# Attention scores from high and low parts of queries and keys in one pass, first loads split, own positions for the edge pairs

## The chip, the core and the metric

The kernel runs on one core of a Trainium2 chip: TensorE (PE), VectorE (DVE), ScalarE (ACT), GpSimd (POOL) and the DMA queues that SP and ACT issue to. The metric is the device time in microseconds (us) of one execution, the median of the runs shown.

## The reference, cut to what matters

32 sequences of 128 tokens with 256 features go through two layers. The first is an attention with 16 heads of 16 dims over a context: queries and keys use the same weights `Wk` and bias `bk`.

```python
q = proj(query, Wk, bk); k = proj(key, Wk, bk); v = proj(values, Wv, bv)
scores = einsum('bhqd,bhkd->bhqk', q, k) / sqrt(dk)
scores_ = softmax(where(allow, scores, NEG))
distcum = cumsum(scores_); dist = sqrt(clip((total - distcum) * |i - j|, 0))
scores = scores * clip(exp(dist * gamma), 1e-05, 1e5)
attn = softmax(where(allow, scores, NEG)); out = attn @ v
```

It ends with an output projection, a layer norm, a feed-forward of width 1024 and another norm. The second layer is a Mamba block (input projection, convolution with four taps, decay scan, gate, output projection) and a cross attention with 8 heads of 32 dims.

## The kernel before

Sequences are worked in 16 pairs (`PAIR` = 2, `T2` = 256 tokens, `NP` = 16). A pair's work is cut into named steps, and the table `AT` gives each step a slot `t`. An iteration has 64 slots (`SLOTS`), a pair lives for up to four iterations (`LAGS` = 3), and in iteration `i` each engine issues, slot by slot, the steps of pairs `i`, `i-1`, `i-2` and `i-3` that stand at `t`, `t+64`, `t+128` and `t+192`. So the table is only an order, one for each engine; what holds the engines together are semaphores. Iterations 4 to 15 are a hardware loop, the others are written out. `LAST` gives the last two pairs other slots for their cross attention, where it may use four PSUM banks in place of the one bank `cross`.

First-layer attention has eight units of four heads in a pair (`UA` = 8, `unit`). `qp` and `kp` project queries and keys into the banks `scores0` and `scores1`. ACT (`q`) scales and writes the queries to `q0` in two versions, in each of which the rows of every other head of 16 rows are zero (`half16`); `spread_q` copies them within SBUF by four transfers into `q0m`, which holds for every head a full 128-row operand with zeros outside that head. DVE (`k`) adds the bias into `k0`. A `score` unit is a mask matmul in bf16 and four float32 matmuls 128x128x128, one for a head. Then come `max1` (DVE), `take` and `exp1` (ACT), `scan` (DVE), `dist` (POOL), `log`, `root`, `eff` (ACT), `dec`, `max2` (DVE), `less2` (POOL), `turn` (PE), `exp2` (ACT), `av` (PE). `scores` has two banks, so unit `u` waits for `take` and `exp1` of unit `u-2`.

The up projection of the feed-forward already works with values split into a high and a low part of type float32r (`w_hi`, `w_lo`, `bT_hi`, `bT_lo`), three products each.

SP loads in this order, in each iteration: `xT` and `cT`, then the four transfers of `spread_q` once `q_ready` is there, then `cTc`, `xin`, and the store of the oldest pair. At the start PE waits for all of `LOADS_A` and for the small set-up steps of DVE before its first matmul.

## Time and profile before

| what | value |
|---|---|
| median of 3 runs | 1447.97 us (1447.95 to 1455.27) |
| the profiled execution | 1455.2 us, its span 1453.4 us |
| PE busy | 1305.7 us, 90% of the span |
| ACT busy | 1180.7 us, 81% |
| DVE busy | 1120.2 us, 77% |
| POOL busy | 479.6 us, 33% |
| mean granted TensorE clock | 0.964 of full |
| DMA | 54.00 MB, 37 GB/s in the mean |

The span runs from the first to the last instruction. Busy times are of instructions as the profiler saw them; matmuls overlap in the pipeline, so what one costs in a stream is the distance from its start to that of the next. PEld is the loading of weights beside PE. The granted clock is the share of full speed that TensorE was given.

### The profile page before, as it was taken

What the parts mean: (1) busy time and instruction counts of PE and PEld (TensorE: products, weight loads), DVE (VectorE), ACT (ScalarE), POOL (GpSimd) and SP (SyncE); (2) the same over time, 40 slices, a digit from 0 to 9 for tenths busy, and PEclk for the clock granted to TensorE, in tenths of its full rate; (3) what the DMA queues carried; (4) which work ended last, traced back from release to release, by engine and by line L of the source; (5) the groups of instructions that cost most, each with busy time, mean ns of one, the idle gap of its engine ahead of it and who ended that gap; (6) DMA issues with size and microseconds to landing.
All of it is one profiled execution on the core that took longest, in us unless ns stands there. A gap on an engine that the chain in (4) does not pass through costs nothing.

```text
span 1453.4 us, 26218 instructions
## 1 busy us (share of the span) xinstructions
PE 1305.7 (90%) x8384; PEld 1155.0 (79%) x8384; DVE 1120.2 (77%) x2155; ACT 1180.7 (81%) x2949; POOL 479.6 (33%) x387
## 2 busy tenths in 40 slices
PE   3668789999999999999999999999999999999776
PEld 2657687988889798888979798887979888887665
DVE  1857897969697887969798796969789796968362
ACT  2758888989798998979898898979898897986353
POOL 3335242423324142424425242333414242431000
PEclk8779999999999999999999999999999999999888
DMA  8010201010100101010010101010010101000000
GB/s 235 15 37 2 73 1 30 30 52 30 51 29 22 58 22 29 29 51 29 26 53 22 29 36 43 29 51 29 22 58 22 29 29 51 29 15 30 15 30 15
DMA packets 32921, 54.00 MB, mean 37 GB/s; under 512 B 5104, under 2 KB 23024, under 8 KB 30576
## 3 DMA queue, kind: packets, MB, share of 16 engines
q1 hardware_dynamic: 29872, 36.06, 8.6%
q10 hardware_dynamic: 3008, 17.43, 3.2%
q8 instruction: 21, 0.34, 0.1%
q14 instruction: 20, 0.16, 0.0%
HBM read 40.76 MB, written 4.33 MB: 31 GB/s over the span
## 4 chain that ended last, share of the span: by engine, by line
PE 58%; DVE 20%; ACT 7%; issue 7%; DMA 3%; SPq 2%; POOL 1%; DVEq 0%; ACTq 0%; POOLq 0%
PE mamba L1057 8%; PE ffn L1169 8%; PE attn_out L1139 6%; PE cross L1057 6%; PE scores L1119 5%; PE ffn L1057 4%; PE scores L1057 4%; DMA q0m<-q 3%; PE mamba L1215 3%; PE turned L1090 3%; PE cross L1290 2%; PE cross L1276 2%; ACT q L563 2%; DVE m L843 2%; DVE decay_all L953 2%
## 5 line engine op out<-in xcount | busy, mean ns | idle before, releaser
L489 POOL TENSOR_TENSOR dec<-e,distg 128x512 f32<-128x512 f32 x128 | 161.0, 1258 | 593.1 <-DVE e L848 440.1
L478 POOL TENSOR_TENSOR dec<-dec,m 128x512 f32<-128x512 f32 x128 | 160.5, 1254 | 209.1 <-DVE m L863 209.1
L587 ACT ACTIVATE dec<-dec,tiny_c,rz 128x128 f32<-128x128 f32 x512 | 212.8, 509 | 7.5 <-POOL dec L489 5.9
L937 DVE SCALAR_TENSOR_TENSOR acc<-mamba,convw,acc 128x254 f32<-128x254 f32 (+2 forms) x288 | 115.4, 469 | 72.2 <-ACT acc L648 72.2
L848 DVE TENSOR_TENSOR_SCAN e<-keep,e 128x516 f32<-128x516 f32 x128 | 162.4, 1269 | 1.4 <-ACT e L578 1.0
L578 ACT ACTIVATE e<-scores,m 128x128 f32<-128x128 f32 x512 | 146.4, 382 | 20.9 <-DVE m L843 20.9
L1119 PEld LDWEIGHTS scores<-k,q0m 128*128 128x128 f32 x1024 | 144.1, 203 | 10.1 <-issue 4.6
L1119 PE MATMUL scores<-k,q0m 128*128 128x128 f32 x1024 | 143.1, 286 | 0.0
L1139 PEld LDWEIGHTS attn_out<-v,e 128*128 128x128 f32 x1024 | 130.5, 197 | 13.5 <-ACT e L601 6.5
L1139 PE MATMUL attn_out<-v,e 128*128 128x102 f32 x1024 | 137.4, 278 | 3.7 <-ACT e L601 3.6
L1169 PE MATMUL ffn<-w,hT 128*128 128x256 f32 x512 | 116.9, 381 | 0.0
L843 DVE TENSOR_REDUCE m<-scores 128x4 f32<-128x512 f32 x128 | 87.3, 682 | 29.8 <-PE scores L1119 28.5
L857 DVE SCALAR_TENSOR_TENSOR dec<-dec,sc 128x512 f32<-128x512 f32 x128 | 102.7, 802 | 9.7 <-ACT dec L596 9.6
L601 ACT ACTIVATE e<-turned 128x512 f32<-128x512 f32 x128 | 75.6, 591 | 41.5 <-PE turned L1090 41.5
L1090 PE MATMUL turned<-ident,dec 128*128 128x128 f32 x512 | 82.9, 287 | 28.1 <-POOL dec L478 28.0
L1169 PEld LDWEIGHTS ffn<-w,hT 128*128 128x128 f32 x512 | 95.9, 190 | 13.9
L863 DVE TENSOR_REDUCE m<-dec 128x4 f32<-128x512 f32 x128 | 87.8, 686 | 5.5
L1090 PEld LDWEIGHTS turned<-ident,dec 128*128 128x128 f32 x512 | 62.6, 148 | 35.6 <-issue 30.7
L1057 PE MATMUL mamba<-xnT,win 128*128 128x256 f32 x384 | 88.9, 381 | 0.7 <-ACT xnT L634 0.7
L953 DVE TENSOR_TENSOR_SCAN decay_all<-decay_all,eye 128x512 f32<-128x512 f32 x64 | 85.5, 1360 | 2.7 <-DMA decay_all<-decay_d 2.7
L596 ACT ACTIVATE dec<-dec 128x512 f32<-128x512 f32 x128 | 80.7, 631 | 4.1
L592 ACT ACTIVATE dec<-dec 128x512 f32<-128x512 f32 x128 | 81.1, 633 | 2.8
(219 smaller groups left out, 3310.9 us busy)
## 6 DMA issues: line engine op xcount, KB each, us to landing
decay_all<-decay_d ACTq DMA_DIRECT2D x16, 1024.0 KB, 4.5
q0m<-q SPq DMA_DIRECT2D x60, 128.0 KB, 2.4
xT<-in_xT SPq DMA_DIRECT2D x16, 256.0 KB, 2.6
cT<-in_cR SPq DMA_DIRECT2D x16, 256.0 KB, 2.8
xin<-in_x SPq DMA_DIRECT2D x16, 256.0 KB, 2.7
cTc<-in_cT SPq DMA_DIRECT2D x16, 256.0 KB, 2.7
out<-co SPq DMA_DIRECT2D x16, 256.0 KB, 2.2
win<-in_win SPq DMA_DIRECT2D x1, 1288.0 KB
```

The source lines that it names most:

```text
L478: V.tensor_tensor(out_, in_, m.unsqueeze(2).broadcast_to([P, 4, P]), ALU.subtract).then_inc(done.sem, 1)
L489: V.tensor_tensor(d, e0[:, u % 2, :, 0:P], heads(distg[:, u % 4, :]), ALU.mult).then_inc(distanced.sem, 1)
L578: last = S.activation(e0[:, u % 2, n_, 1:P + 1], scores[u % 2][:, n_ * P:(n_ + 1) * P], ACT.Exp, bias=m1[:, u % 2, n_:n_ + 1])
L587: last = S.activation(part, part, ACT.Ln, bias=tiny_c[:], scale=rz[:, u % 2, n_:n_ + 1])
L843: V.tensor_reduce(m1[:, u % 2, :], heads(scores[u % 2][:]), AX, ALU.max, negate=True).then_inc(maxed.sem, 1)
L848: V.tensor_tensor_scan(e, keep[:], e, 0.0, ALU.mult, ALU.add).then_inc(cumulated.sem, 1)
L937: V.scalar_tensor_tensor(o, x_[:, :, 0:P - back], convw[:, m, k:k + 1], o, ALU.mult, ALU.add).then_inc(tap_done.sem, 1)
L1057: last = M.matmul(out_, w, x_, start=(n_ == 0), stop=(n_ == len(terms) - 1))
L1090: last = M.transpose(bank_[:, n_ * P:(n_ + 1) * P], src[:, n_ * P:(n_ + 1) * P], ident[:])
L1119: last = M.matmul(scores[u % 2][:, n_ * P:(n_ + 1) * P], q0m[:, n_ // 2, 2 * j + n_ % 2, b * P:(b + 1) * P], k0[:, n_ // 2, b * P:(b + 1) ...
L1139: last = M.matmul(attn_out[:, at_:at_ + WIDE0 * (DH0 + 1)], e1[:, u % 2, n_ * P:(n_ + 1) * P], v0[:, b, hd:hd + WIDE0, :].rearrange("q n d ...
L1169: last = M.matmul(ffn[:, b * D:(b + 1) * D], hT[:, k, b * P:(b + 1) * P], w2[:, k, :], start=(k == 0), stop=(k == FM - 1))
```

## The change

Queries and keys are each written as two parts: ACT rounds projection plus bias to float32r (`q_hi`, `k_hi`), DVE writes the rest (`q_lo`, `k_lo`). The scale 1/sqrt(16) goes into `wk0` and `bk0` at the start, as the root of it in each, and the columns of `wk0` are reordered by dimension. The parts are stored to DRAM (`q_d`, `k_d`) and loaded again so that a head's 16 dims times the four products of parts fill 64 rows: `qs` has rows (chunk, part, dim) twice over, `ks` the two parts side by side, with zeros in the 64 rows of the other chunk. One matmul then gives two heads: weights `qs` for head `i` of both chunks, moving `ks` of 2x128 columns. A unit has two such matmuls instead of four.

`q0` and `k0` now lie in the tile `hT` of the feed-forward, `xb` in `xin`; relu steps wait for the stores of the next pair (`after`). The first loads are `xT`, `wk0`, `bk0`, `cT`, and PE's first matmul waits for those and for the scaling of `wk0` (`wk_ready`); three of the other loads (`EARLY`) go before the first spread, the rest behind it. The set-up of the gammas and of constants moves into slots 9 and 10 of the first iteration. All slots of `AT` are new, `LAST` is gone, and `EDGE` gives slots of their own to the first pair (key 0) and the last two (-2 and -1). The functions `at` and `unit` take the pair for that; elsewhere the diff only adds this argument.

```diff
-    "qp": 1, "q": 3, "kp": 2, "k": 3, "vp": 21, "v": 24, "score": 5, "max1": 6, "take": 14, "exp1": 12, "scan": 14,
...
-    "turn3": ("score3", [3, 5, 6, 8]), "exp3": ("score3", [4, 6, 8, 9]), "av3": ("score3", [5, 7, 9, 10]),
-    "co": ("score3", [6, 8, 10, 11]),
...
-        q0 = sb("q0", [P, KC, 2, T2])
-        q0m = sb("q0m", [P, KC, 8, T2])
-        k0 = sb("k0", [P, KC, T2])
+        qs = sb("qs", [P, H0 // 2, T2])
+        ks = sb("ks", [P, KC, H0 // 2, T2])
+        q_d = nc.dram_tensor("q_d", [KC, 2, P, T2], F32).ap()
+        k_d = nc.dram_tensor("k_d", [KC, 2, P, T2], F32).ap()
...
+        xb = xin
...
+        q0 = hT[:, 0:2 * KC, :].rearrange("q (c x) t -> q c x t", x=2)
+        k0 = hT[:, 2 * KC:4 * KC, :].rearrange("q (c x) t -> q c x t", x=2)
...
+        def own(name, p):
+
+            return EDGE.get(p if p == 0 else p - NP, {}).get(name) if isinstance(p, int) else None
+
+        def at(t, name, p):
+            slots = own(name, p)
+            return t == (slots[0] if slots else AT[name])
...
+        def unit(t, name, p, n=UA, stride=US):
+            slots = own(name, p)
+            if slots:
+                return slots.index(t) if t in slots else None
...
+        LOADS_W = [(wk0[:], a["wk0"]), (bk0[:], a["bk0"])]
...
         LOADS = [
-            (wo0[:], a["wo0"]), (raw_w1[0], a["w1"][:, 0, :]), (raw_w1[1], a["w1"][:, 1, :]),
+            (raw_w1[0], a["w1"][:, 0, :]), (raw_w1[1], a["w1"][:, 1, :]), (w2[:], a["w2"]), (wo0[:], a["wo0"]),
...
-        def spread_q(queue, p):
-
-            queue.wait_ge(q_ready.sem, q_ready.at(p, 1))
-            for j in range(4):
-                queue.dma_start(q0m[32 * j:32 * (j + 1), :, 2 * j:2 * j + 2, :],
-                                q0[32 * j:32 * (j + 1), :, :, :]).then_inc(q_spread.sem, 16)
...
+        EARLY = 3
...
-                eng.dma_start(xT[:], xT_d[:, :, bass.ts(p, T2)]).then_inc(a_loaded.sem, 16)
...
+                if isinstance(p, int) and p == 0:
+                    for dst, src in LOADS_W:
+                        eng.dma_start(dst, src).then_inc(loaded_w.sem, 16)
+                eng.dma_start(cT[:], cR_d[:, :, bass.ts(p, T2)]).then_inc(cT_loaded.sem, 16)
...
+            q_rows = q_d.rearrange("c x (r i) t -> (c x r) (i t)", r=DH0)
+            k_rows = k_d.rearrange("c x (r i) t -> c r x (i t)", r=DH0)
+
+            def spread(p):
+
+                eng.wait_ge(q_lo.sem, q_lo.at(p, 1))
+                eng.dma_start(q_d.rearrange("c x q t -> q c x t"), q0).then_inc(q_out.sem, 16)
+                eng.wait_ge(k_lo.sem, k_lo.at(p, 1))
+                eng.dma_start(k_d.rearrange("c x q t -> q c x t"), k0).then_inc(k_out.sem, 16)
+                eng.wait_ge(q_out.sem, q_out.at(p, 16))
+                eng.dma_start(qs[:].rearrange("q i t -> q (i t)"),
+                              q_rows.unsqueeze(1).broadcast_to([4 * DH0, 2, 8 * T2])).then_inc(q_spread.sem, 16)
+                eng.wait_ge(k_out.sem, k_out.at(p, 16))
+                for e in range(KC):
+                    for half in range(2):
+                        at_ = 64 * e + 32 * half
+                        eng.dma_start(ks[at_:at_ + 32, e, :, :].rearrange("q i t -> q (i t)"),
+                                      k_rows[e, :, :, :]).then_inc(k_spread.sem, 16)
             def load_x(p, first):
                 if not first:
-                    eng.wait_ge(xb_ready.sem, xb_ready.at(p - 1, 1))
+                    eng.wait_ge(s1_done.sem, s1_done.at(p - 1, 1))
...
+            for dst, src in LOADS[:EARLY]:
                 eng.dma_start(dst, src).then_inc(loaded.sem, 16)
+            eng.wait_ge(set_up.sem, 1)
             for i in range(LAGS + 1):
                 if i:
                     eng.wait_ge(v_proj.sem, v_proj.at(i - 1, 1))
                     load_a(i)
-                    spread_q(eng, i)
+                spread(i)
+                if i == 0:
+                    for dst, src in LOADS[EARLY:]:
+                        eng.dma_start(dst, src).then_inc(loaded.sem, 16)
+                if i >= 1:
+                    load_x(i - 1, i == 1)
                 if i >= 2:
                     load_c(i - 2, i == 2)
-                load_x(i, i == 0)
                 if i >= LAGS:
...
+                load_x(i - 1, False)
                 load_c(i - 2, False)
-                load_x(i, False)
...
+            def set_up_gamma():
...
+                if at(t, "q", p):
                     act.wait_ge(q_proj.sem, q_proj.at(p, 1))
-                    act.wait_ge(q_spread.sem, q_spread.at(p, 0))
+                    act.wait_ge(down_done.sem, down_done.at(p - 1, 0))
                     for c in range(KC):
-                        for par in range(2):
-                            last = S.activation(q0[:, c, par, :], scores[0][:, c * T2:(c + 1) * T2], ACT.Identity,
-                                                bias=qb0[:, c, par:par + 1], scale=half16[:, par:par + 1])
-                    last.then_inc(q_ready.sem, 1)
-                    if isinstance(p, int) and p == 0:
-                        spread_q(act, p)
-                u = unit(t, "take")
+                        last = S.activation(q0[:, c, 0, :].bitcast(F32R), scores[0][:, c * T2:(c + 1) * T2], ACT.Identity,
+                                            bias=bk0[:, c:c + 1])
...
+                if at(t, "k", p):
+                    act.wait_ge(k_proj.sem, k_proj.at(p, 1))
+                    act.wait_ge(down_done.sem, down_done.at(p - 1, 0))
+                    for c in range(KC):
+                        last = S.activation(k0[:, c, 0, :].bitcast(F32R), scores[1][:, c * T2:(c + 1) * T2], ACT.Identity,
+                                            bias=bk0[:, c:c + 1])
...
+                        if n == 0:
+                            act.wait_ge(q_out.sem, q_out.at(after(p), 16))
+                        else:
+                            act.wait_ge(k_out.sem, k_out.at(after(p), 16))
...
+            dve.wait_ge(loaded_w.sem, W_LOADED)
+            V.tensor_scalar(wk0[:].rearrange("q c n -> q (c n)"), wk0[:].rearrange("q c n -> q (c n)"), ROOT, None,
+                            ALU.mult).then_inc(wk_ready.sem, 1)
+            V.tensor_scalar(bk0[:], bk0[:], ROOT, None, ALU.mult).then_inc(wk_ready.sem, 1)
...
+                if at(t, "ql", p):
+                    dve.wait_ge(q_hi.sem, q_hi.at(p, 1))
                     for c in range(KC):
-                        last = V.tensor_scalar(k0[:, c, :], scores[1][:, c * T2:(c + 1) * T2], bk0[:, c:c + 1], None, ALU.add)
-                    last.then_inc(k_ready.sem, 1)
-                if at(t, "v"):
+                        last = V.scalar_tensor_tensor(q0[:, c, 1, :].bitcast(F32R), scores[0][:, c * T2:(c + 1) * T2],
+                                                      bk0[:, c:c + 1], q0[:, c, 0, :], ALU.add, ALU.subtract)
+                    last.then_inc(q_lo.sem, 1)
+                if at(t, "kl", p):
+                    dve.wait_ge(k_hi.sem, k_hi.at(p, 1))
+                    for c in range(KC):
+                        last = V.scalar_tensor_tensor(k0[:, c, 1, :].bitcast(F32R), scores[1][:, c * T2:(c + 1) * T2],
+                                                      bk0[:, c:c + 1], k0[:, c, 0, :], ALU.add, ALU.subtract)
+                    last.then_inc(k_lo.sem, 1)
...
-            pe.wait_ge(loaded_a.sem, A_LOADED)
-            pe.wait_ge(set_up.sem, SETUP_A)
+            pe.wait_ge(wk_ready.sem, 2)
...
+                        pe.wait_ge(q_lo.sem, q_lo.at(p, 1))
+                    elif u == 1:
+                        pe.wait_ge(k_lo.sem, k_lo.at(p, 1))
...
-                    for n_ in range(4):
-                        last = M.matmul(scores[u % 2][:, n_ * P:(n_ + 1) * P],
-                                        q0m[:, n_ // 2, 2 * j + n_ % 2, b * P:(b + 1) * P],
-                                        k0[:, n_ // 2, b * P:(b + 1) * P], start=False, stop=n_ == 3)
+                    if u == 0:
+                        pe.wait_ge(q_spread.sem, q_spread.at(p, 16))
+                        pe.wait_ge(k_spread.sem, k_spread.at(p, 64))
+                    for n_ in range(2):
+                        last = M.matmul(scores[u % 2][:].rearrange("q (c n k) -> q c n k", c=KC, n=2)[:, :, n_, :],
+                                        qs[:, 2 * j + n_, b * P:(b + 1) * P].bitcast(F32R),
+                                        ks[:, :, 2 * j + n_, b * P:(b + 1) * P].bitcast(F32R), start=False, stop=n_ == 1)
                     last.then_inc(scored.sem, 1)
...
+    by_dim = np.arange(D).reshape(KC, 8, DH0).transpose(0, 2, 1).reshape(-1)
+    d["wk0"] = chunked(arr("L0_xattn_Wk").T[:, by_dim])
+    d["bk0"] = column(arr("L0_xattn_bk")[by_dim])
```

How it moves PE's work between the key projection and the first score of a pair, in the hardware loop. Before:

```order
L1057 MATMUL scores<-xT,wk 128x256 x4
L1057 MATMUL scores<-cT,wk 128x256 x4
L1083 MATMUL cross<-ident,co 128x128 x4
...
L1139 MATMUL attn_out<-v,e 128x102 x4
L1083 MATMUL ffn<-ident,s 128x128 x4
L1057 MATMUL cross<-xh3T,wq 128x256 x4
...
L1057 MATMUL mamba<-xnT,win 128x256 x8
...
L1090 MATMUL turned<-ident,dec 128x128 x4
...
L1115 MATMUL scores<-later_b,ident_b 128x512
L1119 MATMUL scores<-k,q0m 128x128 x4
```

`scores<-cT,wk` is the key projection, `cross<-ident,co` and `ffn<-ident,s` are transposes, `turned<-ident,dec` the heads' transposes of a unit. In the changed kernel the query projection opens the loop, and behind the key projection stand:

```order
L1172 MATMUL scores<-xT,wk 128x256 x4
...
L1262 MATMUL attn_out<-v,e 128x102 x4
L1172 MATMUL scores<-cT,wk 128x256 x4
...
L1344 MATMUL mamba<-ident,y 128x128 x4
...
L1205 MATMUL turned<-ident,dec 128x128 x4
...
L1172 MATMUL cross<-cTc,wk 128x256 x4
L1262 MATMUL attn_out<-v,e 128x102 x4
L1172 MATMUL mamba<-wout,dtx 128x256 x8
L1198 MATMUL ffn<-ident,s 128x128 x4
```

and, after one more `turned` group:

```order
L1172 MATMUL cross<-wv,cTc 128x256 x4
L1172 MATMUL mamba<-xnT,win 128x256 x4
L1198 MATMUL cross<-ident,co 128x128 x4
...
L1172 MATMUL cross<-xh3T,wq 128x256 x4
...
L1205 MATMUL turned<-ident,dec 128x128 x4
...
L1235 MATMUL scores<-later_b,ident_b 128x512
...
L1242 MATMUL scores<-ks,qs 128x2x128 x2
L1172 MATMUL mamba<-xnT,win 128x256 x4
```

More of PE's work of other pairs now stands between the projection and the first score: the Mamba output projection, both cross projections and half of the convolution's input. The order of SP in the loop, before:

```order
L402 DMA xT<-in_xT 128x2x256
L403 DMA cT<-in_cR 128x2x256
...
L390 DMA q0m<-q 32x2x512 x4
...
L413 DMA cTc<-in_cT 128x2x256
...
L408 DMA xin<-in_x 128x512
```

and now:

```order
L466 DMA xT<-in_xT 128x2x256
L470 DMA cT<-in_cR 128x2x256
...
L478 DMA q_d<-hT 128x4x256
L480 DMA k_d<-hT 128x4x256
...
L482 DMA qs<-q_d 128x1x2048
L488 DMA ks<-k_d 32x1x2048 x4
...
L494 DMA xin<-in_x 128x512
...
L499 DMA cTc<-in_cT 128x2x256
...
L503 DMA out<-co 128x2x256
```

Two stores and five loads take the place of four transfers, and `xin` and `cTc` come behind them.

## Rows read from the trace of the kernel before

**Rows 1.** Windows by stage: PE, PEld, DVE, ACT, POOL busy, granted clock, DMA share, GB/s
```profile
17.04:88.75 71.71, 41.02 (x209) 37.59 (x209) 42.83 (x64) 41.50 (x101) 20.75 (x17) 0.69 0.25 79
88.75:150.70 61.95, 48.58 (x306) 43.30 (x305) 42.05 (x71) 46.48 (x117) 24.01 (x21) 0.94 0.08 22
...
310.50:1221.16 910.66, 869.45 (x5743) 775.02 (x5742) 756.26 (x1463) 806.38 (x2025) 322.48 (x253) 0.99 0.11 35
1221.16:1453.40 232.24, 194.32 (x1171) 165.74 (x1169) 143.35 (x296) 144.39 (x357) 40.31 (x31) 0.92 0.08 25
...
0.00:20.00 20.00, 5.12 (x16) 4.01 (x16) 2.49 (x11) 3.87 (x8) 12.49 (x19) 1.00 0.85 224
...
835.70:837.70 2.00, 2.00 (x10) 1.84 (x9) 1.97 (x4) 2.00 (x7) 1.15 (x1) 0.57 0.53 172
```

**Rows 2.** Waits of PE from 400 to 1200 us: in total, times, longest
```profile
PE cross L1272 <- DVE co L1013: 19.7, 10, 2.0
PE scores L1115 <- DMA q0m<-q: 11.6, 9, 1.3
```

**Rows 3.** Timeline of PE, one score unit: start us, us, what
```profile
814.68 0.38 PE L1115 MATMUL scores<-later_b,ident_b 128*128 128x512 bf16 x1
814.89 1.05 PE L1119 MATMUL scores<-k,q0m 128*128 128x128 f32 x8
815.78 1.89 PE L1057 MATMUL mamba<-xnT,win 128*128 128x256 f32 x8
```

**Rows 4.** Timeline of PE, an up projection and what follows it
```profile
842.43 0.37 PE L1057 MATMUL ffn<-bT_hi,w_hi 128*128 128x256 f32 x1
...
843.90 0.39 PE L1115 MATMUL scores<-later_b,ident_b 128*128 128x512 bf16 x1
```

**Rows 5.** Timeline of PE, groups of the kinds that stand in the cover
```profile
866.70 0.60 PE L1090 MATMUL turned<-ident,dec 128*128 128x128 f32 x4
867.14 1.89 PE L1057 MATMUL cross<-wo,xh3T 128*128 128x256 f32 x8
868.87 0.60 PE L1221 MATMUL mamba<-ident,y 128*128 128x128 f32 x4
869.30 1.03 PE L1139 MATMUL attn_out<-v,e 128*128 128x102 f32 x8
870.17 3.70 PE L1057 MATMUL mamba<-wout,dtx 128*128 128x256 f32 x16
```

**Rows 6.** Timeline of ACT and DVE: query and key evictions, `h`
```profile
888.33 1.93 ACT L563 ACTIVATE q<-scores,qb,half 128x256 f32<-128x256 f32 x4
...
873.91 0.88 DVE L987 SCALAR_TENSOR_TENSOR h<-mamba,ssq,resid 128x256 f32<-128x256 f32 x2 [1.51 <-PE mamba L1057]
...
887.62 0.87 DVE L832 TENSOR_SCALAR k<-scores,bk 128x256 f32<-128x256 f32 x2
```

**Rows 7.** DMA issues: KB each, median us to landing; four issues of SP
```profile
decay_all<-decay_d ACTq DMA_DIRECT2D x16, 1024.0 KB, 4.5
q0m<-q SPq DMA_DIRECT2D x60, 128.0 KB, 2.4
...
out<-co SPq DMA_DIRECT2D x16, 256.0 KB, 2.2
...
wk<-in_wk SPq DMA_DIRECT2D x2, 256.0 KB, 3.9
...
807.10 2.57 SPq L390 DMA_DIRECT2D q0m<-q  x4
```

**Rows 8.** Timeline of PE at the start: first projection, first score
```profile
11.91 3.40 PE L1057 MATMUL scores<-xT,wk 128*128 128x256 f32 x8 [11.91 <-DVE qb L778]
...
28.13 0.61 PE L1115 MATMUL scores<-later_b,ident_b 128*128 128x512 bf16 x1 [11.09 <-DMA q0m<-q]
```

**Rows 9.** Timeline of PE, a wait and the score unit soon after
```profile
833.04 0.39 PE L1272 MATMUL cross<-padmask,ident_b 128*128 128x512 bf16 x1 [1.98 <-DVE co L1013]
...
835.55 1.92 PE L1119 MATMUL scores<-k,q0m 128*128 128x128 f32 x8
```

More of the change, by code:

```diff
@@ L336, in unit3 @@
         def unit3(t, name, p):
-            if ends(p) and name in LAST:
-                ref, offsets = LAST[name]
-                return offsets.index(t - AT[ref]) if t - AT[ref] in offsets else None
-            return unit(t, name, UC, US3)
-        def once3(t, name, p):
-            return unit3(t, name, p) == 0
+            return unit(t, name, p, UC, US3)
         def bank3(p, v):
@@ L363, in build @@
         raw_b2 = y[:, 1, 0:D]
+        LOADS_W = [(wk0[:], a["wk0"]), (bk0[:], a["bk0"])]
         LOADS_A = [
[L366 to L367 removed]
+            (wv0[:], a["wv0"]), (bv_r[:], rows(a["bv0"], D)),
+            (gam[:], rows(a["gammas"], H0)), (later[:], a["later"]),
             (ident[:], a["ident"]), (dist[:], a["dist"]),
@@ L483, in attention @@
             def attention(t, p):
-                u = unit(t, "dist")
+                u = unit(t, "dist", p)
                 if u is not None:
@@ L580, in attention @@
                     last.then_inc(exp1.sem, 1)
-                u = unit(t, "log")
+                u = unit(t, "log", p)
                 if u is not None:
@@ L588, in attention @@
                     last.then_inc(log_d.sem, 1)
-                u = unit(t, "root")
+                u = unit(t, "root", p)
                 if u is not None:
@@ L769, in parts, with set_up_consts @@
                 step(V.tensor_tensor(to[1][:, at_, 0:width], raw, to[0][:, at_, 0:width].bitcast(F32), ALU.subtract))
-            step(V.tensor_scalar(gam[:], gam[:], 0.0, None, ALU.max))
-            step(V.tensor_tensor(gam[:], gam[:], gabs[:], ALU.add))
-            step(V.tensor_tensor(gam2[:], gam[:], gam[:], ALU.mult))
-            step(V.tensor_copy(ident_b[:], ident[:]))
-            step(V.tensor_copy(later_b[:], later[:]))
-            for c in range(KC):
-                for par in range(2):
-                    step(V.tensor_tensor(qb0[:, c, par:par + 1], bk0[:, c:c + 1], half16[:, par:par + 1], ALU.mult))
-            assert n[0] == SETUP_A, n
+            def set_up_consts():
+                dve.wait_ge(loaded_a.sem, A_LOADED)
+                dve.wait_ge(set_up.sem, 4)
+                step(V.tensor_scalar(gam[:], gam[:], 0.0, None, ALU.max))
+                step(V.tensor_tensor(gam[:], gam[:], gabs[:], ALU.add))
+                step(V.tensor_tensor(gam2[:], gam[:], gam[:], ALU.mult))
+                step(V.tensor_copy(ident_b[:], ident[:]))
+                step(V.tensor_copy(later_b[:], later[:]))
+                assert n[0] == SETUP_A, n
             def set_up_inputs():
@@ L838, in attention @@
                                     ALU.add).then_inc(v_ready.sem, 1)
-                u = unit(t, "max1")
+                u = unit(t, "max1", p)
                 if u is not None:
@@ L853, in attention @@
                     V.reciprocal(rz[:, u % 2, :], e0[:, u % 2, :, P]).then_inc(recip1.sem, 1)
-                u = unit(t, "dec")
+                u = unit(t, "dec", p)
                 if u is not None:
@@ L858, in attention @@
                                            ALU.max, ALU.mult).then_inc(decayed.sem, 1)
-                u = unit(t, "max2")
+                u = unit(t, "max2", p)
                 if u is not None:
@@ L887, in ffn_ @@
                 for n in (1, 3):
-                    if at(t, f"relu{n}"):
+                    if at(t, f"relu{n}", p):
                         dve.wait_ge(up_done.sem, up_done.at(p, n + 1))
+                        if n == 1:
+                            dve.wait_ge(q_out.sem, q_out.at(after(p), 16))
+                        else:
+                            dve.wait_ge(k_out.sem, k_out.at(after(p), 16))
                         for c in range(2):
@@ L1127, in attention @@
                     turn_heads(turned, dec0[:, u % 2, :]).then_inc(turned2.sem, 1)
-                u = unit(t, "av")
+                u = unit(t, "av", p)
                 if u is not None:
@@ L1164, in ffn_ @@
                 for b in range(PAIR):
-                    if at(t, f"down{b}"):
+                    if at(t, f"down{b}", p):
                         pe.wait_ge(relu_a.sem, relu_a.at(p, 2))
```

283 lines of the change are left out of this document (146 added, 137 removed), and 83 rows, old and new, of tables (AT, EDGE, LAST).

## The prediction

> **What bounds the kernel now.** I read the windows first, with the borders put where the queue issues each pair's spread of queries: that is the rhythm of the program. In the steady stretch, eleven iterations take 910.66 us, so 82.79 each, and in one of them PE is busy 79.04 us (869.45 / 11), ACT 73.31, DVE 68.75, POOL 29.3 [rows 1]. PE fills 95% of the period, so the period is PE's stream and 3.75 us of idle time. The waits of PE say what that idle time is: over 800 us (9.7 iterations) it waited 19.7 us for `co` before a cross score and 11.6 us for the transfer into `q0m`, about 2.0 and 1.2 an iteration; the sum of the others is small [rows 2]. Nothing else is near PE but ACT, and that is near: 89% of the period. A reader should keep both numbers, since what is taken from PE can be had only down to ACT's 73.3.
>
> The edges are another regime. From the first scores to the second pair's spread (17.04 to 88.75) PE is busy 41 of 71.7 us at a granted clock of 0.69, a mix of TensorE's levels of 1.2 and 2.4 GHz; the last 232 us hold 194 us of PE [rows 1]. There chains of dependent steps set the time.
>
> **The change part by part.** *Score matmuls.* One unit now takes 1.10 us of PE in the steady part: the mask matmul starts at 814.68, the products at 814.89, the next group at 815.78, so 0.21 and 0.89 us [rows 3]. The four products are recorded as eight, each float32 one twice. The change puts two matmuls of 256 moving columns on the bit type of the up projection in their place. There twelve such matmuls, each with its own weights, start at 842.43 and the group behind them at 843.90: 1.47 us, 0.12 each [rows 4]. So 0.89 becomes 0.25, 0.64 less in a unit and 5.2 less in the eight units of a pair. The other bound is the float32 price for the same 256 columns, 1.73 / 4 = 0.43 each [rows 5]: 0.87 for two, a gain of nothing. I take 0.12, since type, columns and weights are the same; a moving operand in two pieces of 128 is all that differs.
>
> The Trainium skill (TensorE: Matmul & The Clock Gate, LDWEIGHTS) gives 107 ns for a weight load of 128 columns and says that the spacing in a stream comes from load and matmul together. Were the two of them in series here, an estimate by that page is 0.21 us a matmul, 0.43 for two, and a gain of 3.7 instead of 5.2 a pair. The up rows, with 0.12 for both, speak for the overlap.
>
> *Evictions.* Before, ACT wrote queries in four pieces (1.93 us) and DVE keys in two (0.87) [rows 6]. Now ACT writes two high pieces of each, again four, and DVE two low pieces of each. DVE's subtract of 128x256 from PSUM costs what `h` does, 0.88 for two [rows 6]; so ACT is unchanged and DVE gets 0.9 us, 69.6 in all. That is hidden under PE while DVE has 8 us to spare.
>
> *The spread.* Before, four transfers of 128 KB within SBUF. Now 512 KB out for each of queries and keys, then 1 MB back for queries and four of 256 KB for keys: 3 MB a pair. The nearest rows: `out`, a 256 KB store, lands in 2.2 us, a 1 MB load in 8 KB rows (`decay_all`) in 4.5, one `q0m` in 2.4 [rows 7]. The key path is the late one: key projection, ACT's high pieces, DVE's low pieces, store, load, score. ACT's keys stand behind `e<-turned`, which waits for the transposes after the key projection: two PE groups of 0.44, the exponential (taken at 0.6) and half of ACT's 1.93, about 3 with some waiting; DVE 0.9; the store about 3.5 with the query load beside it; four issues of 0.64 (2.57 for the four of today) and a landing of 2.5 to 3 [rows 7]. Sum: about 13 us. The new order gives PE this cover between the key projection and the first score: six groups of four transposes at 0.44, two `attn_out` groups at 0.87, four projections at 1.73 and one double one of 3.46, 14.8 us in all [rows 5]. So I charge no wait beyond the 1.2 that was there. Bounds of this cost: nothing, or, at the 224 GB/s of the first 20 us [rows 1], 13.4 us for 3 MB, less what the query half hides (1.5 MB, 6.7), plus two latencies of 2.2 and 2.5 and the 4 us of engines: 15.4 to 22, a wait of 0.6 to 7. On SP the load of `xin` and `cTc` now stand behind the spread. `xin` reaches POOL about 10 us after the low keys, when POOL's next work is the first `dist`, which needs the first score: hidden. With `xb` in `xin` and `q0`, `k0` in `hT`, the added waits are for a sum half an iteration old and for stores some 30 us old: nothing.
>
> *The period.* PE 79.0 - 5.2 = 73.8, ACT 73.3. Two engines level with each other in a fixed order will idle a bit more than one alone: I take 4.0 instead of 3.75, so 77.8, 5.0 less. Bounds: 75.3 (the waits for `co` and `q0m` gone too) and 80.3 (half of the gain lost to ACT and the wait for the spread).
>
> *The start.* PE's first matmul waits 11.91 us for all of the first loads and DVE's small steps, and the first score waits 11.09 us for its transfer, which lay behind the weights in the queues [rows 8]. Now three loads come first; with the landing of 3.9 us that `wk` has today [rows 7], and one DVE step, projection starts at about 7, five us sooner. Then the new, longer spread runs with only 3.3 MB of loads ahead of it, some 14 us at 224 GB/s, and ends at 22 to 26 instead of 28.1. I take 4 us. The other loads now end near 42 us; their users stand at slot 32 and later of the first pair, hidden as I read it.
>
> *Own positions.* They move no work out, only its order. Where chains bind (first pair 71.7 us, last stretch 232 us with 38 idle on PE [rows 1]) a better order may give some us and a worse one take them: I take 3 at the start, 5 at the end, and 0 to 15 as bounds.
>
> **The sum.** Start -4 and -3. Second and third pair (62 us for the second [rows 1]; the latency of the longer spread is half open there): -1 and -3. Twelve periods from the fourth spread to the last, -5.0 each: -60. The last pair's own units: -5, drain -5. Together -81. The profiled execution took 1455.2 us with a span of 1453.4; it lies 7.2 over the median of the three runs (1447.97), so the sum is taken from both: 1374 for such an execution, 1367 for a median one. I predict 1367.
>
> **The rivals.**
> A (0.50), the above: 1350 to 1385.
> B (0.20), ACT becomes the bound: it has 73.3 us in fixed order, with waits for DVE and PE in between. For it: ACT is 89% busy now and would be 94%. Against it: much of its busy time stands in stretches that can move. Period 80 to 81, 2 to 3 less: 1447.97 - 30 - 17 = 1390 to 1412.
> C (0.18), the new order also removes the waits for `co` and `q0m` (3.2 us an iteration) and shortens the edges by more. Against it: with 73.3 on ACT, 75.5 is about the floor. Period 75.5 to 76.3: 1320 to 1350.
> D (0.07), the spread is late in each iteration. PE then waits for `k_spread`, and with it everything on PE behind the first score, ACT's next exponentials and POOL. It decides once the wait is over 5.2 + 1.2, that is a key path of over 21 us against the cover of 14.8. It also costs clock: after a wait of 1.98 us at 833.04 the granted clock over 835.70 to 837.70 was 0.57, and eight score products took 1.92 instead of 1.05 [rows 1, 3, 9], 1 us more. At 9 us of wait: (9 - 6.4 + 1) x 15 = 54 us slower, less 15 at the edges: 1487. Against it: the rows of [rows 7]. The Trainium skill (DMA: Bandwidth & Descriptors, Anatomy of one DMA) speaks for it: completion can take surprisingly long where the write goes to HBM, as both new stores do. The store of `out`, also to HBM, lands in 2.2 us, so the trace does not bear that out.
> E (0.05), the matmuls do not get cheaper, because the split operand streams like a float32 one: periods as now, edges -12: 1436, just faster.
>
> **Numbers.** A measurement of this kernel tells 0.5% from no change. Faster by more: A, B, C and most of E, 0.91; within 0.5%: 0.03; slower: most of D, 0.06. The range leaves out D, E and the end of C: 1330 to 1408.
>
> **What would show it.** Two new score matmuls within 0.25 us behind the mask matmul; PE near 74 and ACT near 73 us busy in a period of 77 to 78.5; waits of PE before the first score under 2 us; first projection near 7 us, first score near 24. I am wrong if PE idles over 6 us a period, if the wait for `ks` or `qs` leads PE's waits, or if PE's clock falls in each iteration.

## The result, and the profile after

The changed kernel takes 1384.98 us (median of 4 runs, 1383.69 to 1388.63), the kernel before 1450.48 us beside it (4 runs, 1447.95 to 1455.27): a ratio of 0.9549, interval [0.9514, 0.9584]. Forecast were 1367 us and a range of 1330 to 1408. The profiled execution took 1388.63 us with a span of 1386.8, to be set against the profiled one of before, with its span of 1453.4.

I read the windows again with the borders at the issue of each pair's query spread, now the store into `q_d`. The first row holds eleven iterations, as in [rows 1]; the second is the end. Columns as there.

```profile
290.17:1155.10 864.93, 813.98 (x5215) 707.60 (x5215) 753.73 (x1487) 785.59 (x2025) 336.82 (x254) 1.00 0.22 70
1155.10:1386.80 231.70, 196.75 (x1189) 165.78 (x1188) 152.21 (x314) 152.03 (x382) 46.17 (x37) 0.97 0.11 38
```

An iteration takes 864.93 / 11 = 78.63 us instead of 82.79: 4.16 less, where 5.0 were forecast. PE is busy 74.0 (79.04 before, 5.04 less), ACT 71.4, DVE 68.5. PE's idle time grew from 3.75 to 4.63.

PE's timeline around one score unit, the answer to [rows 3]:

```profile
781.45 0.38 PE L1235 MATMUL scores<-later_b,ident_b 128*128 128x512 bf16 x1
781.47 0.59 PE L1242 MATMUL scores<-ks,qs 128*128 128x256 f32 x2
781.90 0.60 PE L1205 MATMUL cross<-ident,sc 128*128 128x128 f32 x4
```

From the mask matmul to the next group there are 0.45 us instead of 1.10. Less the 0.21 of the mask, the two products take 0.24, as the up projection's rows had said [rows 4].

PE's waits from 400 to 1200 us, the answer to [rows 2] (engine, what waits, for whom: us in total, times, longest us). The transfer is nearly gone from the list, and waits for POOL, ACT and DVE have come in its place:

```profile
PE turned L1205 <- POOL dec L571: 14.6, 11, 1.4
PE cross L1205 <- ACT sc L822: 14.3, 20, 1.1
PE cross L1395 <- DVE co L1128: 9.9, 21, 0.6
PE ffn L1198 <- DVE s L925: 7.5, 11, 0.8
...
PE scores L1242 <- DMA ks<-k_d: 0.6, 3, 0.2
```

The spread in one iteration, from the timeline of SP, and the DMA issues (KB each, median us to landing; [rows 7] before):

```profile
840.67 0.37 SPq L478 DMA_DIRECT2D q_d<-hT  x1
843.12 0.36 SPq L480 DMA_DIRECT2D k_d<-hT  x1
843.62 0.57 SPq L482 DMA_DIRECT2D qs<-q_d  x1
846.23 2.48 SPq L488 DMA_DIRECT2D ks<-k_d  x4
```

```profile
qs<-q_d SPq DMA_DIRECT2D x16, 1024.0 KB, 5.7
ks<-k_d SPq DMA_DIRECT2D x64, 256.0 KB, 5.3
...
k_d<-hT SPq DMA_DIRECT2D x16, 512.0 KB, 3.1
```

The store and the four issues cost what was forecast (3.1 and 2.5), the landing 5.3 instead of 2.5 to 3. So the key path, from the end of the key projection to the last landing, is about 15.6 us instead of 13. PE's cover (its work between the key projection and the first score) is as long, and PE waits 0.2 us at most in the steady part.

The start, PE's timeline (answers to [rows 8]): projection at 6.98 as forecast (7), but the first product at 27.14, not 24.

```profile
6.98 3.78 PE L1172 MATMUL scores<-xT,wk 128*128 128x256 f32 x8 [6.98 <-DVE bk L862]
...
27.14 0.77 PE L1242 MATMUL scores<-ks,qs 128*128 128x256 f32 x2 [10.13 <-DMA ks<-k_d]
```

Taken from first product to first product of the pairs, the 66.6 us between the two spans divide so: start 1.4, first pair 2.7, second 3.3, third a loss of 0.6, twelve periods 50.3, last pair and drain 9.5.

### The profile page after: what moved, and what is told of

It is laid out like the page before. It is cut to its first block, busy times and chain, and to the rows that moved or that the text cites. A ratio compares the mean times of both kernels' runs of the same rounds, so it can differ in the third digit from the quotient of the medians.

```text
span 1386.8 us, 24897 instructions
## 1 busy us (share of the span) xinstructions
PE 1233.0 (89%) x7616; PEld 1063.2 (77%) x7616; DVE 1123.8 (81%) x2185; ACT 1153.3 (83%) x2949; POOL 500.3 (36%) x387
## 4 chain that ended last, share of the span: by engine, by line
PE 57%; DVE 14%; issue 10%; DMA 7%; POOL 6%; ACT 4%; SPq 2%; DVEq 0%; POOLq 0%; ACTq 0%
PE mamba L1172 9%; PE ffn L1292 7%; PE cross L1172 5%; PE ffn L1172 5%; PE attn_out L1262 5%; PE mamba L1338 4%; DMA ks<-k_d 4%; PE scores L1172 3%; PE turned L1205 3%; PE cross L1413 3%; PE cross L1399 3%; POOL dec L571 3%; DVE e L959 2%; DVE acc L1052 2%; DMA k_d<-hT 2%
## 5 line engine op out<-in xcount | busy, mean ns | idle before, releaser
L582 POOL TENSOR_TENSOR dec<-e,distg 128x512 f32<-128x512 f32 x128 | 165.6, 1294 | 383.1 <-DVE e L959 294.1
L571 POOL TENSOR_TENSOR dec<-dec,m 128x512 f32<-128x512 f32 x128 | 143.3, 1119 | 239.1 <-DVE m L974 239.1
L675 ACT ACTIVATE e<-scores,m 128x128 f32<-128x128 f32 x512 | 150.4, 416 | 0.0
L1262 PE MATMUL attn_out<-v,e 128*128 128x102 f32 x1024 | 140.6, 282 | 3.9 <-ACT e L698 3.7
L968 DVE SCALAR_TENSOR_TENSOR dec<-dec,sc 128x512 f32<-128x512 f32 x128 | 107.6, 840 | 28.3 <-ACT dec L693 28.0
L669 ACT ACTIVATE sc<-scores 128x512 f32<-128x512 f32 x128 | 78.8, 615 | 33.3 <-DVE m L954 33.3
L1172 PE MATMUL mamba<-xnT,win 128*128 128x256 f32 x384 | 93.5, 388 | 0.7 <-ACT xnT L735 0.7
L1242 PE MATMUL scores<-ks,qs 128*128 128x256 f32 x256 | 78.2, 389 | 16.5 <-DMA ks<-k_d 16.3
L689 ACT ACTIVATE dec<-dec 128x512 f32<-128x512 f32 x128 | 83.1, 649 | 1.3
L693 ACT ACTIVATE dec<-dec 128x512 f32<-128x512 f32 x128 | 82.1, 642 | 1.7
L613 POOL TENSOR_TENSOR ez<-zc,ez 128x512 f32<-128x512 f32 x32 | 49.0, 1531 | 95.0 <-ACT ez L775 95.0
```

The source lines that it names most:

```text
L571: V.tensor_tensor(out_, in_, m.unsqueeze(2).broadcast_to([P, 4, P]), ALU.subtract).then_inc(done.sem, 1)
L582: V.tensor_tensor(d, e0[:, u % 2, :, 0:P], heads(distg[:, u % 4, :]), ALU.mult).then_inc(distanced.sem, 1)
L675: last = S.activation(e0[:, u % 2, n_, 1:P + 1], scores[u % 2][:, n_ * P:(n_ + 1) * P], ACT.Exp, bias=m1[:, u % 2, n_:n_ + 1])
L968: V.scalar_tensor_tensor(dec0[:, u % 2, :], dec0[:, u % 2, :], 1e-5, sc0[:, u % 4, :], ALU.max, ALU.mult).then_inc(decayed.sem, 1)
L1172: last = M.matmul(out_, w, x_, start=(n_ == 0), stop=(n_ == len(terms) - 1))
L1262: last = M.matmul(attn_out[:, at_:at_ + WIDE0 * (DH0 + 1)], e1[:, u % 2, n_ * P:(n_ + 1) * P], v0[:, b, hd:hd + WIDE0, :].rearrange("q n d ...
```

## The experiments

Ratios are to the kernel before, run beside each; the changed kernel has 0.9549. Periods are the windows over the same eleven iterations of each profile, divided by 11; each is of one profiled execution, and single iterations can be over 1 us longer than the rest, so that 0.1 or 0.2 us of period are at the edge of what they tell. The question after the result: TensorE was relieved of 5.04 us and only 4.16 came; is TensorE's stream still what sets the period?

**The products alone (a_fp32).**

```diff
-                                        qs[:, 2 * j + n_, b * P:(b + 1) * P].bitcast(F32R),
-                                        ks[:, :, 2 * j + n_, b * P:(b + 1) * P].bitcast(F32R), start=False, stop=n_ == 1)
+                                        qs[:, 2 * j + n_, b * P:(b + 1) * P],
+                                        ks[:, :, 2 * j + n_, b * P:(b + 1) * P], start=False, stop=n_ == 1)
```

> The changed kernel with its 16 score products in plain float32 instead of the single-pass reading; nothing else differs. Theory T (the products were the gain, TensorE's stream sets the period): TensorE gets back about 5 us a pair, so the steady period goes from 78.6 to 83 to 84 us and the time from 1385 to about 1450 (12 periods of 5 and the ends). Rival R (ScalarE, VectorE or the spread sets the period, TensorE has slack): less than half of the 5 us shows, period under 81.2, time under 1418.

Measured: 1433.75 us, ratio 0.9861 [0.9844, 0.9878]. So the cheaper products, beside the rest of the change, are worth 49 us between the medians, and the rest of the change some 1.4% of the kernel before. The window of its eleven iterations:

```profile
301.49:1196.94 895.45, 860.39 (x5391) 751.31 (x5391) 759.63 (x1487) 792.52 (x2025) 335.81 (x254) 1.00 0.22 68
```

TensorE gets back 4.22 us a pair (860.39 / 11 = 78.22) in busy time. The distances between starts say more: 0.86 us for the two products of a unit in the rows below, against 0.24, is 5.0 for eight units; why busy time, whose ends are modelled, shows less was not followed up. The period gets back only 2.77 (81.40). That lies between the two theories: more than half, well short of all. The chain of waits says which half. In one iteration of each, its rows of score products are these (start us, us, what), first in this kernel, then in the changed one:

```profile
803.35 1.13 PE scores L1242 x4
810.15 0.86 PE scores L1242 x4
838.90 0.86 PE scores L1242 x4
844.43 0.86 PE scores L1242 x4
853.44 0.86 PE scores L1242 x4
```

```profile
775.62 0.39 PE scores L1242 x2
781.82 0.24 PE scores L1242 x2
809.97 0.24 PE scores L1242 x2
815.11 0.23 PE scores L1242 x2
823.66 0.23 PE scores L1242 x2
```

Five of the eight units lie on the chain. Their 4.57 us became 1.33, and all of PE's pieces on the chain, summed over five iterations, went from 54.4 to 51.6 us each: 2.8, the period's own difference. The other three units of the changed kernel start at 786.66, 793.25 and 799.66, while the chain runs over VectorE and GpSimd, from 784.95 to 805.63: there PE has time to give.

The Trainium skill (FP8 and Floating Point Precision, TensorE Precision Notes) gives true float32 four passes through the array. The rows agree in direction: such a product costs 0.86 / 2 = 0.43 us here, 3.6 times the 0.12 of the bit type, weight load included.

**Relief of one engine at a time.** Each leaves out a part that the reference has, so that one engine has less to do. (In a_nomask the first product opens the bank in the mask's place.)

```diff
# a_nomask
-                    M.matmul(scores[u % 2][:].rearrange("q (n k) -> q n k", n=4), ident_b[:],
-                             later_b[:].unsqueeze(1).broadcast_to([P, 4, P]), start=True, stop=False)
# a_act
-                    S.activation(dec0[:, u % 2, :], dec0[:, u % 2, :], ACT.Exp, scale=-1.0).then_inc(effect.sem, 1)
+                    S.activation(dec0[:, u % 2, 0:P], dec0[:, u % 2, 0:P], ACT.Exp, scale=-1.0).then_inc(effect.sem, 1)
# a_dve
-                    V.scalar_tensor_tensor(dec0[:, u % 2, :], dec0[:, u % 2, :], 1e-5, sc0[:, u % 4, :],
+                    V.scalar_tensor_tensor(dec0[:, u % 2, 0:P], dec0[:, u % 2, 0:P], 1e-5, sc0[:, u % 4, 0:P],
```

> The changed kernel without the 8 mask products of a pair (the mask is left out of the self-attention scores): 1.7 us less TensorE work a pair, all else equal. Theory T (TensorE's stream sets the period): period 1.2 to 1.7 us shorter, time 15 to 22 us under the changed kernel's. Rival R1 (ScalarE at 71.4 with its waits sets it) or R2 (the spread path sets it): under 0.4 us of period, time within 5 us.

> The changed kernel with the third activation of a unit (the last exponential of the decay) on 128 of its 512 columns, so that the decay of three of four heads stays at the step before: about 2.6 us less ScalarE work a pair. After the run without mask products (TensorE 1.46 us a pair shorter, period only 0.17 shorter) TensorE no longer sets the period alone. Theory A (ScalarE with its waits sets it now): period 1.5 to 2.6 us shorter, 76.0 to 77.1, time 1352 to 1367. Rival P (the chain of dependent steps through all engines, or the spread, sets it): 0.8 us or less, time over 1375.

> The changed kernel with VectorE's decay multiplication of a unit on 128 of 512 columns, so that three of four heads go on without their scores: about 3 us less VectorE work a pair. Theory A (ScalarE sets the period): under 0.5 us of period, time within 8 us of the changed kernel. Rival V (VectorE at 68.5 us with its waits sets it): period 1.5 to 3 us shorter, time 1349 to 1367. Rival P (the chain of dependent steps within a unit sets it): in between, about 0.4 us a unit on the path.

> The changed kernel with two reliefs at once: without the mask products (the mask is left out of the self-attention scores; 1.5 us less TensorE a pair) and with the third activation on 128 of 512 columns (2.3 us less ScalarE a pair). Alone they shortened the period by 0.17 and by nothing. Theory L (level schedule: TensorE's order and ScalarE's order form two rings of nearly the same length, each of which holds the period when the other is relieved): together 0.9 to 1.5 us of period, 77.1 to 77.7, time 1367 to 1375. Rival F (something that neither relief touches sets the period, a transfer, the cross-attention's chain through one bank, or VectorE): as alone, 78.3 or more, time 1380 or more.

> The two reliefs and VectorE's decay multiplication on 128 of 512 columns as well (2.2 us less VectorE a pair; the decay and score of three of four heads are left as they stand). Theory L (three level engines): period 76.5 to 77.2, 1.4 to 2.1 under the changed kernel's 78.6, time 1358 to 1368. Theory L2 (two of the three are level, TensorE and VectorE): most of it here and nearly nothing in the run with two reliefs. Rival F: 78.2 or more even now, time 1378 or more.

| run | taken from an iteration, us | period | median us | ratio |
|---|---|---|---|---|
| changed kernel | | 78.63 | 1384.98 | 0.9549 [0.9514, 0.9584] |
| a_nomask | PE 1.46 | 78.46 | 1384.52 | 0.9530 [0.9513, 0.9547] |
| a_act | ACT 2.28 | 78.75 | 1385.89 | 0.9538 [0.9513, 0.9563] |
| a_dve | DVE 2.20 | 78.45 | 1382.79 | 0.9518 [0.9492, 0.9544] |
| a_two (first two) | PE 1.35, ACT 2.24 | 78.54 | 1384.46 | 0.9524 [0.9507, 0.9541] |
| a_three (all) | PE 1.50, ACT 2.10, DVE 1.92 | 78.01 | 1372.33 | 0.9445 [0.9424, 0.9466] |

The window of a_three:

```profile
284.58:1142.70 858.12, 797.49 (x5127) 696.20 (x5127) 732.60 (x1487) 762.49 (x2025) 326.79 (x254) 1.00 0.23 71
```

Every theory that named one engine fell, mine of TensorE first: 1.46 us less of it brought 0.17. ScalarE does not set the period, nor does VectorE alone: in a_dve one iteration took 79.85 us and the other ten 78.31 in the mean, 0.3 less than in the changed kernel. What a_act's rival P said, a chain of dependent steps through several engines, is what is left. "Two level rings" of TensorE and ScalarE fell as well, since both reliefs together did no more than one (rival F's condition). All three brought 0.62 of period and 12.7 us of time, which lies between theory L and rival F. The third relief, of VectorE, adds 0.53 to the first two, more than it brought alone; that is the sign of L2 (TensorE and VectorE level), though smaller than L2 asked for, and TensorE and VectorE relieved without ScalarE was not run. The chains that ended last show more, here of the changed kernel and of a_nomask (shares of the span by engine):

```profile
PE 57%; DVE 14%; issue 10%; DMA 7%; POOL 6%; ACT 4%; SPq 2%; DVEq 0%; POOLq 0%; ACTq 0%
```

```profile
PE 43%; ACT 22%; DVE 14%; issue 10%; DMA 6%; POOL 3%; SPq 2%; DVEq 0%; ACTq 0%; POOLq 0%
```

In the changed kernel five mask products of 0.21 or 0.22 us stand on the chain of an iteration, 1.1 us together. Without them the chain leaves PE for ACT in a part of most iterations and is 0.17 us shorter: a second chain of nearly the same length lay beside the first. A stretch over POOL is on the chain in all eleven iterations of the changed kernel, of a_act, a_two and a_three, and in ten of a_dve, but in only three of a_nomask, and there the period is as short. In the changed kernel it is this, from the chain of waits:

```profile
795.29 0.61 DVE m L974
...
795.97 1.04 POOL dec L571
797.00 1.42 POOL x1b L595
...
798.56 1.98 issue
800.54 1.19 POOL dec L582
801.73 2.30 issue
...
804.06 1.43 POOL dec L571
...
805.63 0.41 PE turned L1205 x2
```

POOL has the two `x1b` operations (1.47 and 2.08 us) between a unit's `less2` and the next `dist`, and PE waits at 805.63 for what follows. But the "issue" of 2.30 is no time of POOL's own. The timelines of POOL and DVE show what stands there:

```profile
804.06 1.42 POOL L571 TENSOR_TENSOR dec<-dec,m 128x512 f32<-128x512 f32 x1 [2.34 <-DVE m L974]
```

```profile
800.71 1.57 DVE L968 SCALAR_TENSOR_TENSOR dec<-dec,sc 128x512 f32<-128x512 f32 x1
802.20 1.21 DVE L1068 TENSOR_TENSOR_SCAN decay_all<-decay_all,eye 128x512 f32<-128x512 f32 x1
803.33 0.65 DVE L974 TENSOR_REDUCE m<-dec 128x4 f32<-128x512 f32 x1
```

So POOL waits for VectorE, which works in its own order: the decay multiplication, a scan of the Mamba step, then the maximum that `less2` needs. The multiplication is what a_dve and a_three relieve, yet in a_three it took 1.17 us there on a quarter of the columns, beside POOL's `dist` (0.26 at 784.67, with POOL idle), and VectorE then waited 0.67 for the transfer into `decay_all`:

```profile
791.11 1.17 DVE L968 SCALAR_TENSOR_TENSOR dec<-dec,sc 128x128 f32<-128x128 f32 x1
792.94 1.22 DVE L1068 TENSOR_TENSOR_SCAN decay_all<-decay_all,eye 128x512 f32<-128x512 f32 x1 [0.67 <-DMA decay_all<-decay_d]
```

The chain of a_three has the same steps from 785.69 to 796.39, 10.7 us against 10.3. So the relief of VectorE gave nothing here. That this stretch over POOL and VectorE is why the other reliefs brought so little is argued from the rows, and a_nomask speaks against it as the only reason; I did not try a kernel with `x1b` or the scan elsewhere.

**The mask in the kernel before (b_nomask).** The same edit in the old kernel.

> The kernel before without its 8 mask products a pair (the mask is left out of the self-attention scores; about 1.7 us less TensorE a pair). Theory T (before the change TensorE, 79.0 busy beside 73.3 for ScalarE, held the period by itself): period 1.2 to 1.7 us shorter than 82.8, time 1430 to 1437. Rival F (the old order was held by other rings too, so that the gain of the change came from the new order): under 0.5 us of period, time 1446 or more.

Measured: 1450.77 us, ratio 0.9987 [0.9973, 1.0001], period 908.15 / 11 = 82.56 against 82.79. PE was busy 0.80 us an iteration less (860.64 / 11), half of what was meant, so this is a weak dose. It still speaks for rival F: the old period was no pure stream of PE either. A pure stream of PE was the premise of the prediction.

**The order (a_oldtable, a_noedge).**

```diff
# a_oldtable: the old AT, with "ql": 4, "kl": 4, "xb": 69, old set-up slots; both: no own positions
+EDGE = {}
```

> The changed kernel with the general positions of the kernel before (two added for the low parts, the residual load's addition at 69, the set-up steps at their old slots) and no own positions; the single-pass products and the spread stay. Theory D (the new order is what hides the spread): the first score stands about 3 slots behind the key projection again, while the key path takes 15.6 us; TensorE waits 8 to 12 us in each pair and the steady period is 86 to 91 us, time 1490 to 1570. Rival R (the order matters little): period 78.6 to 80, time as without own positions.

> The changed kernel with an empty table of own positions, so that the first and the last two pairs use the general positions. Theory T (own positions work only at the ends): the steady period stays at 78.6 within 0.3, the start is up to 3 us and the end 5 to 20 us longer (the last pairs' cross-attention units fall back to a stride of 9 slots): 1393 to 1408. Rival R (the own positions give the time at the ends almost nothing): under 1392.

The old order: 1621.38 us, ratio 1.1169 [1.1135, 1.1202], period 92.79. PE at the first score of an iteration, and windows of that iteration (the third column from the end is the granted clock):

```profile
904.39 0.80 PE L1175 MATMUL scores<-ks,qs 128*128 128x256 f32 x2 [9.38 <-DMA ks<-k_d]
```

```profile
891.41:905.00 13.59, 4.21 (x22) 3.35 (x21) 3.51 (x9) 5.07 (x10) 0.00 (x0) 0.77 0.89 270
905.00:940.00 35.00, 31.51 (x182) 26.08 (x182) 31.21 (x62) 30.62 (x80) 8.83 (x7) 0.89 0.08 30
940.00:984.00 44.00, 42.58 (x277) 38.76 (x274) 35.08 (x66) 37.32 (x96) 20.78 (x16) 1.00 0.06 18
```

Theory D held, and its price was too low. From 400 to 1200 us PE waited 9 times for `ks`, 89.4 us together, 9.9 each. On top PE was busy 857.09 / 11 = 77.9 us an iteration instead of 74.0 for the same work, at a mean clock of 0.93. 9.9 and 3.9 are 13.8 of the 14.2 us between this period and the changed kernel's.

Without own positions: 1419.54 us, ratio 0.9764 [0.9747, 0.9780], outside of both forecasts. Its three windows are start, steady part, end:

```profile
0.00:298.20 298.20, 222.59 (x1214) 189.29 (x1215) 216.77 (x388) 216.23 (x544) 115.05 (x98) 0.85 0.28 88
298.20:1165.33 867.13, 813.87 (x5216) 707.40 (x5215) 753.24 (x1487) 786.59 (x2025) 336.88 (x254) 1.00 0.23 70
1165.33:1419.00 253.67, 208.55 (x1189) 173.15 (x1188) 152.86 (x314) 152.16 (x382) 48.81 (x37) 0.90 0.11 35
```

Against 290.17, 864.93 and 231.70 these are 8.0, 2.2 and 22.0 us more. The period stays (78.83); the own positions are worth 8 us at the start and 22 at the end. At the end PE is busy 12 us longer for the same matmuls, its mean clock 0.90 instead of 0.97. This compares with the general positions at the ends, not with the old `LAST`.

**The spread (a_ks2, a_kshalf).** Once longer, once shorter. What a_kshalf leaves out is not what its expectation says: rows 0 to 31 of a chunk in `ks` already hold both parts of the keys and face the high part of the queries; the second half is the same 32 rows once more, for the low part of the queries. So the products with the queries' low part go, and the loads are two instead of four as stated.

```diff
# a_ks2, behind the four key loads; PE then waits for 128
+                eng.wait_ge(k_spread.sem, k_spread.at(p, 64))
+                for e in range(KC):
+                    ...
# a_kshalf; PE then waits for 32
-                    for half in range(2):
+                    for half in range(1):
```

> The changed kernel with the four key loads of a pair issued a second time behind the landing of the first, so that the key spread ends some 7 us later. Theory S (the spread lands just as TensorE comes for it, with 0.2 us to spare): TensorE waits about 7 us more before each pair's first score, period 84 to 86, time 1450 to 1475. Rival A (ScalarE sets the period and TensorE has 4 us of idle time to give): period 81 to 83.5, time 1415 to 1445. Rival N (units behind make it up): under 80, under 1402.

> The changed kernel with only two of the four key loads of a pair (the low parts of the keys are left out and stay zero): the last issue comes 1.2 us earlier and half a megabyte less is read, so the spread ends 2 to 3 us earlier. Theory S2 (the spread is on the chain that sets the period): period 1 us or more shorter, time under 1374. Rival A (ScalarE or TensorE set it, the spread is just hidden): period 78.4 to 78.6, time within 4 us of 1385.

a_ks2: 1536.46 us, ratio 1.0575 [1.0548, 1.0602], period 88.60, worse than every forecast. PE's longest wait is the spread (first row), and its busy time grew with the clock at 0.94 (second row):

```profile
PE scores L1248 <- DMA ks<-k_d: 64.9, 9, 7.4
```

```profile
324.50:1299.15 974.65, 843.86 (x5215) 730.13 (x5215) 752.93 (x1487) 791.83 (x2025) 335.12 (x254) 0.94 0.25 74
```

7.2 us of wait an iteration and 2.7 of slower matmuls (843.86 / 11 = 76.7) are 9.9 of the 9.97. The chain of waits shows one iteration's key loads, the landing of the first four and of the second four behind the last issue of each:

```profile
862.77 5.87 DMA ks<-k_d
...
870.51 5.46 DMA ks<-k_d
```

The spread ends 7.3 us later (875.97 instead of 868.64), and PE waits 7.2 of them. Nothing behind makes it up: the spread as it is has no slack.

a_kshalf: 1379.35 us, ratio 0.9505 [0.9477, 0.9534]; the interval overlaps the changed kernel's. Its period is 78.62, the same to 0.01. The fifth pair's spread starts at 282.65 instead of 290.17: after a first wait of 9.6 us instead of 10.1 the second to fourth pair no longer wait for `ks` (5.6 us together in the changed kernel). In the period that is rival A; the time is 5.6 us under the changed kernel's, by the ends. The key loads stand on the changed kernel's chain of waits in four of the eleven iterations and on this one's in none, at the same period: they tie there with other work. So the spread is just hidden in the steady part and open at the start.

**Loads ahead of the first spread (a_early).**

```diff
-        EARLY = 3
+        EARLY = 14
```

> The changed kernel with 14 instead of 3 of the later weight loads issued ahead of the first pair's spread, in a stretch in which the queue has nothing to issue (7.0 to 12.6 us); 11 issues of about 0.48 us leave the place behind the key loads. Theory W (the first pair's set-up waits for the last weight load, which lands near 40 us): it lands near 35 us, the set-up steps start earlier, the time is 1 to 4 us shorter, 1381 to 1384. Rival C (the loads come into the way of the first spread, or the first pair is held by its chain of units and not by set-up): no difference, or up to 2 us longer.

Measured: 1393.65 us, ratio 0.9593 [0.9577, 0.9609]. SP's timeline of the first spread:

```profile
13.86 0.44 SPq L478 DMA_DIRECT2D q_d<-hT  x1
...
25.23 0.62 SPq L482 DMA_DIRECT2D qs<-q_d  x1
```

SP waits for the store of the queries before it issues `qs`: 11.4 us from issue to issue, against 4.3 in the changed kernel (12.63 to 16.95) and 2.95 in the steady part. PE then waited 19.5 us for `ks` instead of 10.1. Rival C is right, and its "up to 2 us" too small. No run with the full computation beat the changed kernel.

## Why the prediction was right, and where its terms were off

The products got cheaper, the spread stayed hidden, and the time, 1384.98, lies in case A by its last 0.02 us. Against 66.6 us between the spans the sum said 81. The period, 78.63, lies just beyond the 77 to 78.5 given as a sign.

- Score matmuls: 5.2 us of PE a pair forecast, 5.04 measured. The estimate by the Trainium skill (TensorE: Matmul & The Clock Gate, LDWEIGHTS) with load and matmul in series, 0.43 us for two, is not borne out: 0.24. Case E fell.
- The period, -60 forecast, -50.3 measured. PE's busy time came as forecast, 74.0 for "PE 79.0 - 5.2 = 73.8". The step that was mis-sized is the one before it, "so the period is PE's stream and 3.75 us of idle time", by which all of PE's 5.2 us count and only 0.25 of idle time is added. The products alone were worth 2.77 us of period for 5.0 of PE by the distances between starts, as only five of eight units lie on the chain. PE's idle time was 4.63, not 4.0. The other 1.39 us between 82.79 and a_fp32's 81.40 go with the rest of the change (order, evictions, spread, 0.8 us less of PE's busy time). That is a remainder, not split further.
- ACT: forecast unchanged at 73.3, measured 71.4; DVE: forecast 69.6, measured 68.5. Neither difference was followed up. Case B's reason, ScalarE as the bound, is contradicted by a_act.
- The spread: key path of 13 us forecast, 15.6 measured. The landing, 2.5 to 3 by the rows of `q0m` (128 KB within SBUF each), was 5.3 for 256 KB each from DRAM. In the steady part it cost nothing, as forecast. It was closer than the sum showed, though: a_ks2 gave back every added microsecond, and more.
- The start: -4 forecast, -1.4 measured, by the same landing and by the loads ahead of it (first product 27.14, not 24). Projection at 7 was right. First pair -2.7 for -3, second -3.3 for -1, third +0.6 for -3.
- Last pair and drain: -9.5 for -10. That agrees as a sum; a_noedge shows that the own positions alone carry more than the 8 us I gave them.
- Case C fell: the waits for `co` stayed (9.9 us in the same stretch, half of before), and others came. Case D's condition, a spread later than its cover, was not met; a_oldtable shows it met. There it cost 1621, not 1487: its period is 10.0 us over the kernel before (92.79 against 82.79), not 3.6. The wait was 9.9 and the slower clock 3.9, against 9 and 1, and of the 6.4 us that I set against them 3.8 came. That kernel lacks the own positions too, 35 us by a_noedge.

## What to carry to other kernels

When one engine is busy 95% of the period, a microsecond taken from it is worth one only where the chain of waits runs over the instruction: count the units on the chain, and price those. In a level schedule other chains lie within tenths of a microsecond: adding work to one engine shows what lies on the chain (a_fp32), while relieving one engine, or two, may show nothing. An "issue" in the chain can be a wait: the timelines of that engine and of its releaser tell. A transfer that is just hidden has a price on one side only, and a wait also costs the clock behind it: here 2.7 us of slower matmuls for 7.2 of wait.

## What the runs showed of the hardware

- Four key loads of 256 KB each, issued behind a load of 1 MB, landed 5.3 us after their issue in the median. Little of that is the load ahead: in a_ks2 the last of them landed after 5.87 us with it and after 5.46 when issued again with the earlier loads landed (5.8 to 6.4 and 5.1 to 5.5 over eleven iterations). In a_early, on the other hand, the 512 KB store stands behind 24 loads of the start, and its successor was issued 11.4 us after it. The Trainium skill (DMA: Bandwidth & Descriptors, Queues, rings and completion order) says that each engine takes descriptors in ring order; a_early agrees.
- In a_oldtable the granted clock was 0.77 in the stretch with the wait of 9.38 us and still 0.89 in the 35 us behind it, a mix of the levels of 1.2 and 2.4 GHz, although PE was busy 31.51 of them; then 1.00 again.
- In the changed kernel VectorE's decay multiplication of 128x512 took 0.66 us at 872.56, with POOL idle, and 1.57 at 879.28, while POOL's `dist` ran from 879.12 for 1.17. The scan took 1.21 at 869.31 and 1.70 at 876.39, beside `x1b` (875.54 to 879.16). In a_three the multiplication on a quarter of the columns took 0.26 with POOL idle and 1.17 beside `dist`. That the two engines hinder each other is argued from these times, no run was made for it.
